# Layer 1's first set of tokens ranked a batch earlier, its experts ahead of the last batch's norm and logits

## The chip, the cores and the metric

One core of one Trainium2 chip runs the whole two-layer model in one launch. The metric is the time of an execution on the device, in microseconds, median over the runs shown. All arithmetic is float32, but for the small matrices of the ranking.

## The reference, cut to what matters

```python
# x: 8 batches x 512 tokens x 128 features; both layers: x += gate * part(layernorm(x) * scale + shift)
x = layer0(x)                                      # attention, then two of eight experts for each token
h = layernorm(x) * (1 + ca) + sa
x = x + ga * attention(h)                          # layer 1, within each batch
h = layernorm(x) * (1 + cb) + sb
indices = argmax(h @ Wr + br)                      # one of E = 8 experts for each token
for i in range(E):                                 # reference: every expert over every token, masked
    xi = h * (indices == i)
    out = out + relu(xi @ W1[i] + b1[i]) @ W2[i] + b2[i]
x = x + gb * out
```

The kernel computes each token with its own expert only; what the other seven experts add for a zeroed token is the same for all tokens and is folded into a bias row for each expert.

## The kernel before, in words

**Stages.** Layer 0's attention, layer 0's experts, layer 1's attention, layer 1's experts, in this order. In layer 1's attention the outer loop runs over batches `b` = 0 to 7 and the inner over four row tiles `j` = 0 to 3 of 128 tokens. Each engine has its own `body(L, b)`, with that engine's share written out by hand; engines meet at semaphores and each executes its own list strictly in order. A position in the order is written (b, j).

**After the attention of a batch**, its rows are normalised (`ln2_stats`, `deviations`, `moe_input` on VectorE, with a share on ScalarE for all but batch 7), written to `Hc`, copied to the big row table `R` by SyncE (`keep`, L443), transposed on TensorE (`post_tr`, L631), evacuated by ScalarE (`post`) and multiplied by the router (`router`, L641); VectorE takes the logits (`router_out`).

**Sets.** Tokens go to the experts in three sets: batches 0 to 3, batches 4 and 5, batches 6 and 7 (`SETS`). A set is ranked in numbered parts by `route(L, g, part)` on VectorE: 1 takes the logits, 2 finds the best expert, 3 hands TensorE a 0/1 matrix. TensorE counts with two small products (`ranks`, L658 and L659). Part 4 reads the counts (L1444 to L1447), part 5 makes each token's row number (`slot`, L1461, semaphore `slot_ready`), part 6 counts tiles for each expert (L1535 and on), part 7 writes a list with each tile's expert and place (L1496 to L1503, semaphore `route_done`). `ROUTE_AT` and `RANKS_AT` say where in the attention's order these stand.

**Scatter.** GpSimd then scatters the set's rows, 128 at a time, to the experts' regions in DRAM (`scatter`, L891): 16 pieces for the first set, 8 for each other. A row has 385 floats: normalised input, token number, gate row, residual. So the first set's scatter waits for its slots, for the kept rows, and for `gb_in`: the gate rows of all eight batches, which SyncE loads with one 256 KB transfer for each batch (`load_gate_rows`, L347), broadcast from one row of DRAM.

**Experts.** Layer 1 has 40 tiles of 128 rows, four to a `quad`: 8 tiles for the first set, 8 for the second, 24 for the last, which takes what is left of all. SyncE loads a tile's rows (L423) into a ring of eight buffers, and its first weight matrix (L391) into a ring of four (`fetch1`, four tiles each). TensorE does `x_tr(t + 2)` (L699), `up(t + 1)` (L707), `down(t)` (L714); ScalarE evacuates; VectorE forms the output rows (`expert_out`, L1588 to L1590); GpSimd scatters them to the output (`rows_out`, L913). A ring buffer is loaded again when `rows_out` of the tile eight before has landed. SyncE holds `fetch1(2)` and `fetch1(4)` behind `routed(1, s)`, which waits for the set's `route_done` and its scatter. Between come `pad_tails` (L432), which zero the row block behind each expert's region once the last set's slots are known:

```python
            routed(1, 0)
            sp.wait_ge(up_mm[0], BIAS + ALL[0])
            fetch1(0)
            keep(1, NB - 1)
            fetch1(1)
            routed(1, 1)
            fetch1(2)
            sp.wait_ge(slot_ready, 6)
            pad_tails(1, slice(0, 4))
            fetch1(3)
            pad_tails(1, slice(4, 8))
            routed(1, LAST)
```

`quad(L, q, between)` takes a list of functions; the n-th is run behind the quad's n-th tile on that engine.

Of the kernel before, what the change touches and what calls it, by code (L numbers as in the profile page):

```python
# [35 lines left out]
NB = 8  # L36
# [11 lines left out]
LAST = 2  # L48
# [17 lines left out]
BIAS = 4  # L66
# [6 lines left out]
RANKS_AT = [[(5, 2), (7, 2)], [(6, 2)]]  # L73
SP, PE, Activation, DVE = (mybir.EngineType.SP, mybir.EngineType.PE, mybir.EngineType.Activation, mybir.EngineType.DVE)
# [7 lines left out]
def adaln_kernel(nc, L0_attn_q, L0_attn_wq, L0_attn_wk, L0_attn_wv, L0_attn_wo,  # L82
# [15 lines left out]
    with ctx:  # L98
# [165 lines left out]
        hT2_ready = sem2("hT2_ready")  # L264
# [14 lines left out]
        xT_ready = sem2("xT_ready")  # L279
# [46 lines left out]
        def _(sp):  # L326
# [158 lines left out]
            for q in range(NB - 1):  # L485
                keep(1, q)
                if q in (3, 4):
                    for b in range(4 * q - 12, 4 * q - 8):
                        load_gate_rows(b)
            routed(1, 0)  # L490
            sp.wait_ge(up_mm[0], BIAS + ALL[0])
            fetch1(0)
            keep(1, NB - 1)
            fetch1(1)
            routed(1, 1)
# [16 lines left out]
        def _(pe):  # L512
# [148 lines left out]
            def body(L, b):  # L661

                for j in range(J):
                    n = 4 * b + j
                    if j == 1 and b >= 2:
                        post_tr(L, b - 2)
                    if j == 1 and b >= 1 and L == 0:
                        out_proj(b - 1, b - 2)
                    prob_tr(L, n)
                    if n + 3 < NB * J:  # L670
                        scores(L, n + 3)
                    if n >= 1:
                        prob_v(L, n - 1)
                    if j == 0 and (b - 1, 2) == RANKS_AT[L][0]:
                        pe.wait_ge(rank_read, 3 * L + 1)
                    if j == 0 and b + 1 < NB:
                        head_g(L, b + 1)
                    if j == 1 and b >= 2:
                        router(L, b - 2, b)
                    if (b, j) in RANKS_AT[L]:  # L680
                        ranks(L, RANKS_AT[L].index((b, j)))
                    if j == 2 and b + 1 < NB:
                        head_v(L, b + 1)
                    if j == 3 and b + 2 < NB:
                        head_tr(L, b + 2)
                    if L == 0 and (b, j) == (1, 2):
                        setup_experts()
# [51 lines left out]
            for L in (0, 1):  # L739
                NQ = ALL[L] // 4  # L740
# [25 lines left out]
                if L == 1:  # L766
                    ranks(1, 1)
                    post_tr(1, NB - 1)
                    router(1, NB - 1, NB)
                    pe.wait_ge(rank_read, 5)  # L770
                    ranks(1, LAST)
                x_tr(L, 0, 0)
                x_tr(L, 0, 1)
                up(L, 0, 0)
                pe.wait_ge(route_done, 3 * L + 1)

                if L == 1:
                    quad(1, 0)
                    quad(1, 1)
                    pe.wait_ge(route_done, 5)  # L780
                    quad(1, 2)
                    quad(1, 3)
                    pe.wait_ge(route_done, 6)
                    for q in range(4, NQ - 1):
                        quad(1, q)
                    quad(1, NQ - 1, last=True)
                    return
                def last_post():
                    pe.wait_ge(xT_ready[0], BIAS + 7)
                    post_tr(0, NB - 1)  # L790
                    pe.wait_ge(hT2_ready[0], BIAS + NB)

                quad(0, 0)
# [23 lines left out]
        def _(pool):  # L817
# [149 lines left out]
            for t in range(ALL[1]):  # L967
                rows_out(t)
                if t in (3, 7):
                    scatter(1, LAST, t // 4, 2)  # L970


        @block.scalar
        def _(act):
# [144 lines left out]
            for L in (0, 1):  # L1119
# [13 lines left out]
                if L == 0:  # L1133
                    squares(NB - 2)
                    setup(1)
                if L == 1:
                    post(1, NB - 1)
                x_out(L, 0, 0)
# [3 lines left out]
                if L == 1:  # L1142
                    quad(1, 1)
                    act.wait_ge(route_done, 5)
# [23 lines left out]
        def _(dve):  # L1168
# [438 lines left out]
            for L in (0, 1):  # L1607
# [13 lines left out]
                if L == 1:  # L1621
                    attn_out(NB * J - 1)
                    ln2_stats(1, NB - 1)
                    deviations(1, NB, True, False, False)
                    router_out(1, NB - 2)
                    moe_input(1, NB - 1)
                    route(1, 0, 6)
                    route(1, 0, 7)
                    route(1, 1, 4)
                    route(1, 1, 5)  # L1630
                    router_out(1, NB - 1)
                    for part in (1, 2, 3, 4, 5):
                        route(1, 2, part)
                    quad(1, 0, [lambda: route(1, 1, 6), lambda: route(1, 1, 7)])
                    quad(1, 1, [lambda: route(1, 2, 6), lambda: route(1, 2, 7)])
                    for q in range(2, NQ):
                        quad(1, q)
                    return
# [52 lines left out]
```

## Time and profile before

| | before |
|---|---|
| median of 3 runs (lowest, highest) | 571.4 us (570.39 to 574.49) |
| the profiled execution's own time | 572.4 us |
| its span, first to last instruction | 570.7 us |
| mean granted clock of TensorE | 0.943 |
| busy: PE (matmul) | 471.5 us, 83% |
| busy: DVE (VectorE) | 359.7 us, 63% |
| busy: ACT (ScalarE) | 317.9 us, 56% |
| busy: POOL (GpSimd) | 251.5 us, 44% |
| chain that ended last: PE, DVE, POOL, DMA, issue | 19%, 12%, 10%, 9%, 9% |

Layer 1's attention takes roughly 330 to 442 us of the span and its experts 456 to the end. The profile's busy shares are means over stages. In its tables, PE is TensorE's matrix products, PEld its weight loads, SPq SyncE's queue. A row of a timeline gives start, duration, engine, line, operation, output from inputs, shape and count, and in brackets the idle time before it with what ended that. In the chain of waits a row is one merged step: start, duration, what ran.

### The profile page before, as it was taken

The numbers are of one execution on the slowest core, as the hardware profiler recorded it, in microseconds if no ns is written. First come the engines' busy times: TensorE is split into PE (matmuls) and PEld (weight loads), VectorE is DVE, ScalarE is ACT, GpSimd is POOL, SyncE is SP. The second block draws the span as 40 slices with busy tenths as digits, with TensorE's granted clock in tenths as the row PEclk, the third lists the DMA queues.
The fourth block names the chain that finished last, engine by engine and source line by source line (L and its number), as shares of the span: only waits on it lengthen the run. The fifth ranks groups of instructions, "written<-read, shape, count | busy, mean of one in ns | idle before, by whom it ended". The sixth has DMA issues, their size and how long they took to land.

```text
span 570.7 us, 13042 instructions
## 1 busy us (share of the span) xinstructions
PE 471.5 (83%) x3333; PEld 402.4 (71%) x3334; DVE 359.7 (63%) x1423; ACT 317.9 (56%) x983; POOL 251.5 (44%) x289
## 2 busy tenths in 40 slices
PE   3879997986798789799999899898996259669992
PEld 1457775765698789799959767666775258569992
DVE  3688888798646771344116858999978847224441
ACT  1456776553556666566638676777664035346661
POOL 4141111057571077150463677775205656625442
PEclk9999999788879999999999989999999569889997
DMA  6099400012376578588967431221243398977870
GB/s 194 2 286 287 136 20 2 18 52 70 95 208 185 166 225 246 169 226 233 262 159 199 127 99 41 57 56 39 63 106 133 143 332 250 291 226 205 259 222 11
DMA packets 78256, 87.07 MB, mean 153 GB/s; under 512 B 9084, under 2 KB 57175, under 8 KB 78196
## 3 DMA queue, kind: packets, MB, share of 16 engines
q1 hardware_dynamic: 70772, 69.55, 42.0%
q0 software_dynamic: 7424, 16.81, 9.1%
q8 instruction: 26, 0.43, 0.3%
q14 instruction: 34, 0.28, 0.2%
HBM read 60.57 MB, written 22.08 MB: 145 GB/s over the span
## 4 chain that ended last, share of the span: by engine, by line
PE 19%; DVE 12%; POOL 10%; DMA 9%; issue 9%; SPq 1%; ACT 0%; POOLq 0%; ACTq 0%; DVEq 0%
PE ps_s L707 6%; PE ps_o L714 6%; POOL xs_scratch L891 5%; POOL yg L902 4%; DMA xt<-xs_scratch 3%; DMA out_dram<-probT,xt 3%; PE ps_s L594 2%; DVE acc L1370 2%; DVE stats L1271 1%; DVE negm L1338 1%; PE ps_o L612 1%; PE ps_a L699 1%; DMA xs_scratch<-pad 1%; DMA xs_scratch<-R,slot 1%; DVE R L1350 1%
## 5 line engine op out<-in xcount | busy, mean ns | idle before, releaser
L1092 ACT ACTIVATE V<-ps_s,b1T 128x128 f32<-128x128 f32 x448 | 128.2, 370 | 67.7 <-PE ps_s L707 67.5
L891 POOL DMA_INDIRECT xs_scratch<-R,slot x96 | 95.3, 993 | 103.2 <-DVE slot L1461 75.4
L714 PE MATMUL ps_o<-W,V 128*128 x896 | 121.8, 280 | 7.9 <-ACT V L1092 5.5
L707 PE MATMUL ps_s<-xT,W 128*128 128x128 f32 x896 | 124.6, 284 | 0.0
L714 PEld LDWEIGHTS ps_o<-W,V 128*128 128x128 f32 x896 | 111.0, 195 | 10.1 <-issue 9.7
L707 PEld LDWEIGHTS ps_s<-xT,W 128*128 128x128 f32 x896 | 114.5, 200 | 0.8 <-ACT V L1092 0.4
L612 PEld LDWEIGHTS ps_o<-V,probT 128*128 128x128 f32 x512 | 68.1, 195 | 29.8 <-issue 26.0
L902 POOL DMA_INDIRECT yg<-ys_scratch,yslot x64 | 63.3, 989 | 56.9 <-DMA ys_scratch<-yt 27.6
L1582 DVE TENSOR_TENSOR yt<-ps_o,B 128x128 f32<-128x128 f32 x72 | 20.7, 290 | 87.6 <-PE ps_o L714 62.3
L612 PE MATMUL ps_o<-V,probT 128*128 128x128 f32 x512 | 68.7, 278 | 1.9 <-ACT probT L979 1.9
L594 PE MATMUL ps_s<-hT,gT 128*128 128x512 f32 x128 | 68.0, 619 | 0.8 <-ACT gT L979 0.8
L913 POOL DMA_INDIRECT out_dram<-probT,xt x40 | 39.3, 984 | 48.4 <-DVE probT L1590 41.9
L979 ACT ACTIVATE xT<-ps_a 128x128 f32<-128x128 f32 x112 | 32.4, 289 | 49.9 <-PE ps_a L699 49.4
L1005 ACT ACTIVATE prob<-ps_s,negm 128x512 f32<-128x512 f32 x64 | 43.7, 684 | 26.1 <-DVE negm L1338 26.1
L1338 DVE TENSOR_REDUCE negm<-ps_s 128x1 f32<-128x512 f32 x64 | 43.8, 684 | 8.3 <-PE ps_s L594 7.5
L870 POOL TENSOR_TENSOR xn<-R,rdev 128x512 f32<-128x512 f32 x16 | 16.7, 1046 | 70.1 <-DVE nb L1301 70.1
L1588 DVE TENSOR_TENSOR probT<-ps_o,B 128x128 f32<-128x128 f32 x40 | 11.7, 291 | 55.2 <-PE ps_o L714 54.6
L979 ACT ACTIVATE probT<-ps_s 128x512 f32<-128x512 f32 x64 | 38.0, 594 | 12.7 <-PE ps_s L600 12.2
L600 PE MATMUL ps_s<-ident,prob 128*128 128x128 f32 x256 | 40.4, 282 | 3.3 <-ACT probT L979 3.3
L600 PEld LDWEIGHTS ps_s<-ident,prob 128*128 128x128 f32 x256 | 31.5, 149 | 5.4 <-ACT prob L1005 3.0
L631 PE MATMUL ps_a<-ident,Hc 128*128 128x128 f32 x64 | 11.7, 311 | 23.4 <-DVE Hc L1326 19.5
L631 PEld LDWEIGHTS ps_a<-ident,Hc 128*128 128x128 f32 x64 | 7.8, 155 | 31.7 <-DVE Hc L1326 23.8
(230 smaller groups left out, 684.8 us busy)
## 6 DMA issues: line engine op xcount, KB each, us to landing
W<-in_L_ffn_W_dram SPq DMA_DIRECT2D x112, 256.0 KB
xt<-xs_scratch SPq DMA_DIRECT2D x40, 192.5 KB, 3.7
prob<-xs_scratch SPq DMA_DIRECT2D x72, 64.0 KB
ys_scratch<-yt SPq DMA_DIRECT2D x36, 128.0 KB
R<-Hc SPq DMA_DIRECT2D x16, 256.0 KB, 2.7
R<-in_L_attn_q_dram SPq DMA_DIRECT2D x8, 256.0 KB, 4.0
R<-mod_scratch SPq DMA_DIRECT2D x8, 256.0 KB, 10.0
xs_scratch<-pad SPq DMA_DIRECT2D x1, 1540.0 KB, 10.6
```

The costliest lines, as they stand in the source:

```text
L594: mm(ps_s[:, n % 3, :], gT[:, b % 2, j * P:(j + 1) * P], hT[:, b % 2, :], start=True, stop=True).then_inc(s_mm[L], 1)
L600: last = tr(ps_p[:, 1, c * P:(c + 1) * P], prob[:, n % 2, c * P:(c + 1) * P], ident[:, :])
L612: last = mm(ps_o[:, n % 2, 0:D], probT[:, n % 2, c, :], V[:, b % 2, c, :], start=(c == 0), stop=(c == J - 1))
L707: last = mm(ps_s[:, r % 2, c * P:(c + 1) * P], W1[:, r, c * P:(c + 1) * P], xT[:, r % 2, :], start=True, stop=True)
L714: last = mm(ps_o[:, r % 2, 0:D], hTm[:, r % 2, c, :], W2[L][:, bass.ds(e, 1), c, :].rearrange("p a d -> p (a d)"), start=(c == 0), stop=(c ...
L891: g.indirect_dma_start(out=xs_d[L], out_offset=bass.IndirectOffsetOnAxis(ap=slot[L][:, COL[L][s] + c:COL[L][s] + c + 1], axis=0), in_=R[:, ...
L902: g.indirect_dma_start(out=yg[:, t % RING, k, :], out_offset=None, in_=ys_d[0:tiles_ * P, :], in_offset=bass.IndirectOffsetOnAxis(ap=yslot ...
L913: g.indirect_dma_start(out=out.rearrange("b s d -> (b s) d"), out_offset=bass.IndirectOffsetOnAxis(ap=xt1[:, t % 8, D:D + 1].bitcast(I32), ...
L979: return fn(out_, in_, ACT.Copy)
L1005: fn(prob[:, n % 2, :], ps_s[:, n % 3, :], ACT.Exp, bias=negm[:, k:k + 1], accum_out=rowsum[:, k:k + 1]).then_inc(exp_done[L], 1)
L1092: last = fn(hTm[:, r % 2, c, :], ps_s[:, r % 2, c * P:(c + 1) * P], ACT.Gelu if L == 0 else ACT.Relu, bias=b1T[L][:, bass.ds(e * HC + c, 1)])
L1338: v.tensor_reduce(negm[:, k:k + 1], ps_s[:, n % 3, :], AX.X, ALU.max, negate=True).then_inc(negm_ready[L], 1)
```

## The change

Six edits, all in layer 1:

- Ranking of the first set: parts 1 to 3 stand at (5, 2), `ranks` at (5, 3) behind `head_tr`, parts 4 and 5 at (6, 0), part 6 at (6, 1), part 7 at (6, 2). Before, part 1 stood at (5, 2), part 2 at (5, 3), part 3 at (6, 0), `ranks` at (6, 2), parts 4 and 5 at (6, 3), parts 6 and 7 after attention.
- TensorE's wait for `rank_read`, which guards the bank that `head_g` writes next, moves from batch 7 to batch 6.
- Gate rows: all eight loads behind the fourth `keep`; before, four behind the fourth and four behind the fifth.
- SyncE issues `fetch1(1)` ahead of batch 7's `keep`.
- Batch 7's norm, input and logits, and the second set's parts 6 and 7, stand between the outputs of tiles 0 to 5 on VectorE; the last set's parts 1 to 7 behind outputs 5 to 12. TensorE does batch 7's transposes and logits inside quad 1, and the last `ranks` inside quad 2; ScalarE evacuates the transposes inside quad 1.
- GpSimd scatters the last set's two halves behind output rows 7 and 9; before, behind 3 and 7.

```diff
-            [[(5, 2), (5, 2), (5, 3), (6, 0), (6, 3), (6, 3)],
+            [[(5, 2), (5, 2), (5, 2), (5, 2), (6, 0), (6, 0), (6, 1), (6, 2)],
              [(7, 2), (7, 2), (7, 3), (7, 3)]]]
-RANKS_AT = [[(5, 2), (7, 2)], [(6, 2)]]
+RANKS_AT = [[(5, 2), (7, 2)], [(5, 3)]]
...
                 keep(1, q)
-                if q in (3, 4):
-                    for b in range(4 * q - 12, 4 * q - 8):
+                if q == 3:
+                    for b in range(NB):
                         load_gate_rows(b)
             routed(1, 0)
             sp.wait_ge(up_mm[0], BIAS + ALL[0])
             fetch1(0)
+            fetch1(1)
             keep(1, NB - 1)
-            fetch1(1)
             routed(1, 1)
...
-                    if j == 0 and (b - 1, 2) == RANKS_AT[L][0]:
+                    if j == 0 and b - 1 == RANKS_AT[L][0][0]:
                         pe.wait_ge(rank_read, 3 * L + 1)
...
-                    if (b, j) in RANKS_AT[L]:
+                    if j == 2 and (b, j) in RANKS_AT[L]:
                         ranks(L, RANKS_AT[L].index((b, j)))
...
                     if j == 3 and b + 2 < NB:
                         head_tr(L, b + 2)
+                    if j == 3 and (b, j) in RANKS_AT[L]:
+                        ranks(L, RANKS_AT[L].index((b, j)))
...
                 if L == 1:
                     ranks(1, 1)
-                    post_tr(1, NB - 1)
-                    router(1, NB - 1, NB)
-                    pe.wait_ge(rank_read, 5)
-                    ranks(1, LAST)
...
+                def last_post():
+                    pe.wait_ge(xT_ready[L], BIAS + 7)
+                    post_tr(L, NB - 1)
+                    pe.wait_ge(hT2_ready[L], BIAS + NB)
+
+                def last_ranks():
+                    pe.wait_ge(rank_read, 5)
+                    ranks(1, LAST)
+
                 if L == 1:
                     quad(1, 0)
-                    quad(1, 1)
+                    quad(1, 1, [last_post, lambda: router(1, NB - 1, NB)])
                     pe.wait_ge(route_done, 5)
-                    quad(1, 2)
+                    quad(1, 2, [last_ranks])
...
                 rows_out(t)
-                if t in (3, 7):
-                    scatter(1, LAST, t // 4, 2)
+                if t in (7, 9):
+                    scatter(1, LAST, (t - 7) // 2, 2)
...
-                if L == 1:
-                    post(1, NB - 1)
...
-                    quad(1, 1)
+                    quad(1, 1, [lambda: post(1, NB - 1)])
...
                     attn_out(NB * J - 1)
-                    ln2_stats(1, NB - 1)
-                    deviations(1, NB, True, False, False)
-                    router_out(1, NB - 2)
-                    moe_input(1, NB - 1)
-                    route(1, 0, 6)
-                    route(1, 0, 7)
                     route(1, 1, 4)
                     route(1, 1, 5)
-                    router_out(1, NB - 1)
-                    for part in (1, 2, 3, 4, 5):
-                        route(1, 2, part)
-                    quad(1, 0, [lambda: route(1, 1, 6), lambda: route(1, 1, 7)])
-                    quad(1, 1, [lambda: route(1, 2, 6), lambda: route(1, 2, 7)])
-                    for q in range(2, NQ):
+                    router_out(1, NB - 2)
+                    quad(1, 0, [lambda: route(1, 1, 6), lambda: ln2_stats(1, NB - 1),
+                                lambda: deviations(1, NB, True, False, False), lambda: moe_input(1, NB - 1)])
+                    quad(1, 1, [lambda: route(1, 1, 7), lambda: (router_out(1, NB - 1), route(1, 2, 1)),
+                                lambda: (route(1, 2, 2), route(1, 2, 3))])
+                    quad(1, 2, [lambda: route(1, 2, 4), lambda: route(1, 2, 5), lambda: route(1, 2, 6)])
+                    quad(1, 3, [lambda: route(1, 2, 7)])
+                    for q in range(4, NQ):
                         quad(1, q)
```

## Rows read from the trace of the kernel before

**Rows 1.** Chain of waits, us, us, step: end of the first scatter to t39.
```profile
452.24 2.72 DMA xs_scratch<-R,slot
...
497.64 5.59 DMA xs_scratch<-pad
504.17 2.41 DMA xt<-xs_scratch
...
556.11 0.89 PE ps_o L714 x8
```

**Rows 2.** Timeline of GpSimd, 430 to 458: first pieces of two sets' scatters.
```profile
432.43 1.03 POOL L891 DMA_INDIRECT xs_scratch<-R,slot  x1 [18.82 <-DVE slot L1461]
...
455.26 0.97 POOL L891 DMA_INDIRECT xs_scratch<-R,slot  x1 [2.05 <-DVE slot L1461]
```

**Rows 3.** Timeline of SyncE's issues, 455 to 486.
```profile
456.03 0.37 SPq L423 DMA_DIRECT2D xt<-xs_scratch  x1
...
482.35 2.59 SPq L432 DMA_DIRECT2D xs_scratch<-pad  x4
```

**Rows 4.** Timeline of TensorE, 456 to 512: transpositions of t12 and t16.
```profile
492.82 0.47 PE L699 MATMUL ps_a<-ident,xt 128*128 128x128 f32 x1 [5.65 <-DMA xt<-xs_scratch]
...
506.62 0.47 PE L699 MATMUL ps_a<-ident,xt 128*128 128x128 f32 x1 [4.41 <-DMA xt<-xs_scratch]
```

**Rows 5.** Timeline of VectorE in attention: the first set's parts 2 to 5.
```profile
415.16 0.28 DVE L1401 TENSOR_REDUCE row<-score 128x16 f32<-128x128 f32 x1
...
419.25 0.22 DVE L1439 CAST Mb<-M 128x128 bf16<-128x128 f32 x1
...
429.09 0.28 DVE L1444 COPY tot<-ps_b 128x128 f32<-128x128 f32 x1
...
430.19 0.29 DVE L1447 TENSOR_TENSOR tot<-tot,ps_b 128x128 f32<-128x128 f32 x1
...
431.98 0.17 DVE L1461 CAST slot<-slotf 128x16 int32<-128x16 f32 x1
```

**Rows 6.** Timeline of TensorE in attention: batch 7's `head_g`, at (6, 0).
```profile
415.93 1.02 PE L576 MATMUL ps_b<-hT,A 128*128 128x512 f32 x2
```

**Rows 7.** Timeline of VectorE after attention: batch 7's statistics, parts 6 and 7.
```profile
442.08 0.87 DVE L1271 BATCH_NORM_STATS2 stats<-R 128x6 f32<-128x128 f32 x4
...
447.98 0.42 DVE L1535 TENSOR_TENSOR cmpt<-num,thr 128x256 f32<-128x256 f32 x1
...
452.29 0.17 DVE L1503 CAST eid<-sumf 128x8 int32<-128x8 f32 x1
```

**Rows 8.** View of line 347, gate rows: all eight; then the one issued at 406.4.
```profile
L347 SPq DMA_DIRECT2D R<-mod_scratch x8: 508/606/2074, 404.6 to 417.8; - x8
...
DMA to landing us min/median/max: 8.3/10.0/12.3
...
DMA to landing us min/median/max: 11.1/11.1/11.1
```

**Rows 9.** Timeline of VectorE, 456 to 502: last set's parts, outputs 0 and 12.
```profile
457.35 0.22 DVE L1444 COPY tot<-ps_s 128x64 f32<-128x64 f32 x1 [0.45 <-PE ps_s L659]
...
459.93 0.17 DVE L1461 CAST slot<-slotf 128x8 int32<-128x8 f32 x1
467.01 0.29 DVE L1588 TENSOR_TENSOR probT<-ps_o,B 128x128 f32<-128x128 f32 x1 [6.91 <-PE ps_o L714]
...
479.93 0.35 DVE L1496 TENSOR_TENSOR cmpt<-upto_t,iotaT 128x192 f32<-128x192 f32 x1
...
482.15 0.18 DVE L1503 CAST eid<-sumf 128x24 int32<-128x24 f32 x1
...
500.46 0.29 DVE L1588 TENSOR_TENSOR probT<-ps_o,B 128x128 f32<-128x128 f32 x1 [1.14 <-PE ps_o L714]
```

**Rows 10.** Timeline of TensorE after attention: batch 7's logits.
```profile
449.93 1.87 PE L641 MATMUL ps_b<-RW,hT 128*128 128x8 f32 x8 [0.69 <-ACT hT L979]
```

**Rows 11.** Windows: stretch, length, busy of PE, PEld, DVE, ACT, POOL, granted clock, DMA share, GB/s.
```profile
450.00:460.00 10.00, 2.54 (x11) 2.02 (x11) 8.29 (x40) 0.28 (x1) 6.42 (x7) 0.50 0.56 155
```

More of the change, by code:

```diff
@@ L787, in _ @@
                     return
[L788 to L791, printed above, removed]
                 quad(0, 0)
```

## The prediction, made before the change was run

> Tiles are counted t0 to t39: the first set (batches 0 to 3) fills t0 to t7, the second (4, 5) t8 to t15, the last (6, 7) t16 to t39.
>
> **What bounds the kernel now.** I read the chain of waits first. It leaves layer 1's attention at the indirect scatter of the first set, whose last piece lands at 454.96, and later runs through zeroing the region tails (in at 503.23) and the load of t16's rows at 504.17 [rows 1]. Behind that TensorE is dense: eight multiplications down take 0.89, as many up the same, a tile 1.9 with its transposition [rows 1]. So the stretch to explain ends where t16's rows arrive; 24 tiles follow either way.
>
> Then GpSimd's timeline: the first set's scatter starts at 432.43, when VectorE has its slots, and the second's at 455.26, again released by slots [rows 2]. Then SyncE's issues: the first expert load leaves at 456.03, 1.07 after the first scatter landed, and four tails take 2.59 to issue [rows 3]. Last TensorE: t12's and t16's rows are transposed at 492.82 and 506.62, both after a wait for a transfer [rows 4]. From the first load to t12 is 36.8, to t16 50.6. These two intervals are what the change must keep short.
>
> **The change part by part.**
>
> *Ranking earlier.* Parts 2 and 3 move into tile 2 of batch 5: the first of part 2's five instructions stands at 415.16, part 3's cast at 419.25 [rows 5]. Parts 4 and 5 took 429.09 to 432.15 (3.06), and TensorE was let go after the fourth of their instructions, at 430.48 (1.39) [rows 5]. They now stand at the end of batch 6's tile 0, where the cast was. Slots: 419.25 + 3.06 = 422.3, 9.9 sooner than 432.15.
>
> *The wait that moves with it.* TensorE must not write the next `gT` product into the bank that holds the ranks, so in batch 6 it waits for `rank_read` ahead of `head_g(7)`: from 415.93 [rows 6] to 419.25 + 1.39 = 420.6, 4.7 later. Behind it stand the fifth batch's transposes, the scores of batch 7 and its router; ScalarE's `gT` and VectorE's row maxima wait for them. Parts 6 and 7, which followed attention in 4.48 (447.98 to 452.46) [rows 7], now lie in batch 6 too. The end of attention is later by 0, if slack takes it all, to 9.2, if none does; the same wait a batch later falls away, and I take 4.
> What hides it: the scatter runs to about 445, and expert loads cannot start sooner. With the last row of attention at 442.1 [rows 7] + 4 and parts 4 and 5 of the second set behind it, VectorE is free by 450, 10 before its first expert output below. Past that margin each microsecond would count.
>
> *Gate rows.* All eight 256 KB loads now follow the fourth keep, at 404.6, and the scatter needs the last. Before, two groups of four took 8.3 to 12.3 each to land [rows 8]. The first group was in by 406.4 + 11.1 = 417.5, the second by 417.8 + 12.3 = 430.1.
> Lower bound: the eighth is issued by 412 and takes 8.3, so 420.3, before the slots. Upper bound: both groups one after the other, 12.9 + 14.2 after 404.6, 431.7. I take the spacing of landings: the first at 412.9, then 1.5 apiece in the first group and 2.0 in the second (from 424.2 at the earliest), so 412.9 + 7 x 1.75 = 425.2. It lies nearest the loads' own rows, and it binds instead of the slots. Batch 4's keep queues behind these loads; ScalarE needs its buffer only in batch 7.
> The Trainium skill, page "DMA: Bandwidth & Descriptors", section "Anatomy of one DMA — SWDGE (gpsimd) path", fits 2.0 us plus bytes over 436 GB/s to one DMA. By that estimate all eight would be in some 7 us after the first, and the sum would be that of rival 2; the trace disagrees, with 8.3 to 12.3 for 256 KB.
>
> *Start of the experts.* Scatter 425.3, landed 22.5 later (432.43 to 454.96), first load 1.07 behind: 448.9 instead of 456.03, **7.1 sooner**.
>
> *From the first load to t16.* Here VectorE's order changes most, and all of it lies on the path:
> - To its first expert output 11.0 (456.03 to 467.01) [rows 9]; this stays, as the second scatter again shares the DMA engines.
> - Then in series: outputs 0 to 4 at 0.98 each (three instructions like that at 467.01, some 0.33 apart), parts 6 and 7 of the second set, 4.5, and batch 7's statistics, deviations and two passes, 5.7 (442.08 to 447.98, less a copy): 15.1. Before, batch 7's 5.7 ran ahead of the experts. `route_done` 5 comes at 26.1.
> - SyncE stands at `routed(1, 1)`: 1.07 and t8's rows 2.41 more, 29.6. TensorE meanwhile waits in its order for batch 7's transposes; from batch 7's input to the end of its logits was 3.7 (448.1 to 451.80) [rows 10], at a granted clock of 0.50, the lower level of 1.2 GHz [rows 11], and a tile follows: about 29 to 30. Take 30.0.
> - Output 8 is 2.0 + 2 x 1.9 + 0.98 behind, 36.8. Part 4, output 9 and part 5 of the last set: 2.75 (457.35 to 460.10) [rows 9] + 0.98, 40.5. Only now are its slots ready; before, at 460.1, they lay ready long before use.
> - SyncE, which waits for slots ahead of `fetch1(3)`: registers 1.07, four tails 2.59, registers 1.07, 45.2. t12's rows stand behind four tails on the same queue: between 2.41 (rows alone) and 5.59 (a tail); I take 4.0, the middle. **t12 at 49.2 instead of 36.8.**
> - Output 12 ends 8.6 after t12's transposition (492.82 to 501.44), part 7 of the last set takes 2.4 (479.93 to 482.33) [rows 9], then 1.07 and 2.41: **t16 at 63.7 instead of 50.6.** The last scatter, behind output rows 0 to 9 on GpSimd, lands some 57 after the first load, and the tails about 60: neither ends last.
>
> The first set's outputs leave GpSimd sooner, as the last scatter now stands behind t7 and t9, not t3 and t7: t12's buffer is free early and the wait for t4's output row goes. What is late next is the slots.
>
> **Sum:** 13.1 longer from a start 7.1 sooner: t16 at 448.9 + 63.7 = 512.6, 6.0 later than 506.62. Against the profiled execution's 572.4 (span 570.7) that is 578.4; it lies 1.0 above the median of 571.4, so by the median **577.4**. Layer 0 keeps its order and costs nothing.
>
> **Rivals.** 1. *The early start carries through, faster.* If batch 7's chain fitted into VectorE's idle time between outputs, t16 would come 7.1 sooner: 564.3. For it: before, VectorE idled 6.91 ahead of the first output [rows 9]. Against: in program order that chain now stands behind output 1, and three releases to SyncE are behind it. It decides if the interval to t16 stays under 52.0, which makes 1%.
> 2. *The gate rows do not bind.* Slots at 422.3 set the scatter; first load 445.9, t16 3.0 later: 574.4, no difference. For it: the 8.3 may be mostly latency, shared by loads in flight. Against: the last of four was slower each time.
> 3. *The change does not bring the start forward.* Eight loads run at the rate of two groups: scatter at 431.7, first load 455.3, 12.4 later than before at t16: 583.8. For it: the upper bound above. Against: the second group's slow start, with the first nearly in, need not recur when they follow without a gap.
>
> **How the numbers follow.** Forecast 0.48, rival 1 0.18, rival 2 0.19, rival 3 0.15. A measurement of this kernel can tell about 1%, 5.7 us, from no change. The forecast sits on that edge: its own range is 573 to 581 (tail and row landings 1.6 either way, TensorE's clock 1, attention 1.5), so 0.20 of it is within 1%, 0.28 slower. Rival 2 is within 1% for 0.18. So faster 0.18, within 1% 0.38, slower 0.44. Range 567 to 584: it leaves out most of rival 1 and the far end of rival 3.
>
> **What would show it.** Slots of the first set near 422, its scatter starting some microseconds behind them and released by a transfer; `head_g(7)` near 421; the first expert load near 449; VectorE's batch-7 statistics between outputs 1 and 2; t8's rows behind `route_done` 5; tails issued some 41 after the first load; t12 and t16 at 498 and 513 with waits for transfers ahead of them. Wrong if the scatter starts at the slots (rival 2), at 430 or later (rival 3), or if t16 is transposed before 500 (rival 1).

## The result, and the profile after

The changed kernel takes 583.64 us (580.11 to 587.88, 4 runs) beside 570.89 for the kernel before in the same session (570.33 to 574.49, 4 runs): a ratio of 1.0201, interval 1.0149 to 1.0253. It is slower, by 1.5 to 2.5 per cent. The profiled execution was the slowest of the four, 587.88, with a span of 586.1 and a mean granted clock of 0.917.

The page of the changed kernel: first line, and busy time of TensorE and VectorE (us, share, instructions).

```profile
span 586.1 us, 13041 instructions
...
PE 481.0 (82%) x3333; PEld 411.2 (70%) x3334; DVE 359.7 (61%) x1423; ACT 318.2 (54%) x983; POOL 251.5 (43%) x289
```

VectorE does exactly as much work as before, TensorE is busy 9.5 us longer, at the lower mean clock. So what has grown is waiting, and TensorE's time at that clock. I follow the path in the order of time. VectorE's timeline, from the first set's slots to part 7 of the last set:

```profile
423.40 0.17 DVE L1461 CAST slot<-slotf 128x16 int32<-128x16 f32 x1
...
449.15 0.35 DVE L1350 SCALAR_TENSOR_TENSOR R<-ps_o,rinv,R 128x128 f32<-128x128 f32 x1
...
465.63 0.29 DVE L1588 TENSOR_TENSOR probT<-ps_o,B 128x128 f32<-128x128 f32 x1 [12.78 <-PE ps_o L716]
...
476.95 1.14 DVE L1326 SCALAR_TENSOR_TENSOR Hc<-Hc,rdev,MB 128x128 f32<-128x128 f32 x4
...
480.40 0.31 DVE L1503 CAST eid<-sumf 128x8 int32<-128x8 f32 x1
...
493.20 0.29 DVE L1588 TENSOR_TENSOR probT<-ps_o,B 128x128 f32<-128x128 f32 x1 [0.64 <-PE ps_o L716]
...
497.53 0.17 DVE L1461 CAST slot<-slotf 128x8 int32<-128x8 f32 x1
...
517.93 0.18 DVE L1503 CAST eid<-sumf 128x24 int32<-128x24 f32 x1
```

The slots come at 423.57, where before they came at 432.15 [rows 5]. The second line is the last row of attention; before, it stood here:

```profile
441.70 0.35 DVE L1350 SCALAR_TENSOR_TENSOR R<-ps_o,rinv,R 128x128 f32<-128x128 f32 x1
```

Next come the gate rows' loads, the scatter's pieces on GpSimd (first and last of the first set, first of the second), and two transfers from the chain of waits, the last piece's landing and the rows of t2:

```profile
L347 SPq DMA_DIRECT2D R<-mod_scratch x8: 508/1201/3703, 405.4 to 418.6; - x8
...
DMA to landing us min/median/max: 8.2/9.7/10.6
```

```profile
428.20 1.03 POOL L893 DMA_INDIRECT xs_scratch<-R,slot  x1 [13.72 <-DMA R<-Hc]
...
448.12 0.97 POOL L893 DMA_INDIRECT xs_scratch<-R,slot  x1 [0.30 <-issue]
453.04 0.96 POOL L893 DMA_INDIRECT xs_scratch<-R,slot  x1 [3.95 <-DVE slot L1461]
```

```profile
448.12 4.42 DMA xs_scratch<-R,slot
455.77 5.79 DMA xt<-xs_scratch
```

The scatter no longer starts at its slots, as it did before [rows 2], but 4.6 behind them. The profile names the kept rows as the releaser, but a wait for several semaphores is put down to one of them. The kept rows that the scatter waits for are those of batches 0 to 3; the last of them left at 404.76 and took 2.6, and batch 4's, which left at 419.11 and took 9.3, was in only after the scatter had started. The last gate load, issued at 418.6, took 8.8, so it landed at 427.4, 0.8 ahead of the scatter. Experiment f3 decides this below. The first expert load then leaves at 453.62, 2.4 sooner than before [rows 3]. SyncE's issues:

```profile
453.62 0.37 SPq L423 DMA_DIRECT2D xt<-xs_scratch  x1
...
481.62 0.34 SPq L423 DMA_DIRECT2D xt<-xs_scratch  x1
...
498.19 2.06 SPq L432 DMA_DIRECT2D xs_scratch<-pad  x4
501.70 0.35 SPq L423 DMA_DIRECT2D xt<-xs_scratch  x1
...
518.96 0.35 SPq L423 DMA_DIRECT2D xt<-xs_scratch  x1
```

These are the first load, then t8's rows, 0.9 behind `eid` at 480.71, the tails 0.5 behind the last set's slots, t12's rows behind the tails, and t16's rows 0.9 behind part 7. Each of the releases behind the first load is VectorE's. On TensorE (`head_g(7)`, batch 7's transposes, then the transpositions of t8, t12 and t16):

```profile
421.96 2.07 PE L576 MATMUL ps_b<-hT,A 128*128 128x512 f32 x2 [3.80 <-DVE tot L1447]
...
478.19 1.08 PE L631 MATMUL ps_a<-ident,Hc 128*128 128x128 f32 x4 [4.20 <-issue]
...
485.21 0.45 PE L701 MATMUL ps_a<-ident,xt 128*128 128x128 f32 x1
...
506.89 0.47 PE L701 MATMUL ps_a<-ident,xt 128*128 128x128 f32 x1 [11.85 <-DMA xt<-xs_scratch]
...
521.40 0.47 PE L701 MATMUL ps_a<-ident,xt 128*128 128x128 f32 x1 [5.35 <-DMA xt<-xs_scratch]
```

TensorE stands 11.85 ahead of t12, where before it stood 5.65 [rows 4]. From the first load t12 is 53.3 and t16 67.8 away; before, 36.8 and 50.6. So 17.2 longer from a start 2.4 sooner, 14.8 in this pair of profiles; from t16 to the end is 64.7 against 64.1 before.

The windows of the changed kernel (stretch, length, busy of PE, PEld, DVE, ACT, POOL, granted clock, DMA share, GB/s):

```profile
470.00:480.00 10.00, 4.75 (x33) 3.81 (x32) 9.06 (x43) 2.11 (x7) 3.35 (x4) 0.78 0.18 61
480.00:490.00 10.00, 10.00 (x51) 10.00 (x52) 2.57 (x11) 3.96 (x15) 1.70 (x2) 0.53 0.68 206
...
500.00:510.00 10.00, 3.11 (x16) 3.11 (x17) 0.00 (x0) 1.07 (x5) 7.56 (x9) 0.51 0.99 312
```

From 480 to 490 TensorE is busy without a gap, but at 0.53, almost all of it at the lower level, 1.2 GHz; in the stretch before, where it stood 4.20 for batch 7's input (ready at 478.09), it was busy for 4.75 of 10. From 500 to 510 VectorE does nothing at all, and TensorE starts only at 506.89, with t12's rows, while GpSimd scatters the last set and the DMA engines are busy for 0.99.

### The profile page after: what moved, and what is told of

The parts are those of the page before. It is cut to its first block, busy times and chain, and to the rows that moved or that the text cites. A ratio compares the mean times of both kernels' runs of the same rounds, so it can differ in the third digit from the quotient of the medians.

```text
span 586.1 us, 13041 instructions
## 1 busy us (share of the span) xinstructions
PE 481.0 (82%) x3333; PEld 411.2 (70%) x3334; DVE 359.7 (61%) x1423; ACT 318.2 (54%) x983; POOL 251.5 (43%) x289
## 4 chain that ended last, share of the span: by engine, by line
PE 21%; DVE 15%; DMA 8%; issue 8%; POOL 7%; SPq 1%; ACT 1%; POOLq 0%; DVEq 0%; ACTq 0%
PE ps_s L709 8%; PE ps_o L716 8%; DMA xt<-xs_scratch 4%; POOL yg L904 4%; POOL xs_scratch L893 2%; DVE negm L1338 2%; DVE stats L1271 2%; DVE acc L1370 1%; PE ps_a L701 1%; DMA out_dram<-probT,xt 1%; PE ps_s L594 1%; DMA xs_scratch<-R,slot 1%; DVE R L1350 1%; PE ps_o L612 1%; DVE mv L1274 1%
## 5 line engine op out<-in xcount | busy, mean ns | idle before, releaser
L893 POOL DMA_INDIRECT xs_scratch<-R,slot x96 | 95.1, 990 | 101.8 <-DVE slot L1461 60.6
L716 PE MATMUL ps_o<-W,V 128*128 x896 | 124.6, 284 | 9.4 <-ACT V L1094 5.6
L709 PE MATMUL ps_s<-xT,W 128*128 128x128 f32 x896 | 128.6, 290 | 0.0
L716 PEld LDWEIGHTS ps_o<-W,V 128*128 128x128 f32 x896 | 114.1, 199 | 11.9 <-issue 11.8
L709 PEld LDWEIGHTS ps_s<-xT,W 128*128 128x128 f32 x896 | 118.7, 206 | 0.6 <-ACT V L1094 0.2
L1582 DVE TENSOR_TENSOR yt<-ps_o,B 128x128 f32<-128x128 f32 x72 | 20.7, 291 | 88.5 <-PE ps_o L716 72.7
L600 PE MATMUL ps_s<-ident,prob 128*128 128x128 f32 x256 | 41.7, 289 | 1.4 <-ACT prob L1007 0.8
L701 PE MATMUL ps_a<-ident,xt 128*128 128x128 f32 x40 | 13.0, 325 | 28.0 <-DMA xt<-xs_scratch 27.3
```

The costliest lines, as they stand in the source:

```text
L600: last = tr(ps_p[:, 1, c * P:(c + 1) * P], prob[:, n % 2, c * P:(c + 1) * P], ident[:, :])
L709: last = mm(ps_s[:, r % 2, c * P:(c + 1) * P], W1[:, r, c * P:(c + 1) * P], xT[:, r % 2, :], start=True, stop=True)
L716: last = mm(ps_o[:, r % 2, 0:D], hTm[:, r % 2, c, :], W2[L][:, bass.ds(e, 1), c, :].rearrange("p a d -> p (a d)"), start=(c == 0), stop=(c ...
L893: g.indirect_dma_start(out=xs_d[L], out_offset=bass.IndirectOffsetOnAxis(ap=slot[L][:, COL[L][s] + c:COL[L][s] + c + 1], axis=0), in_=R[:, ...
```

## The experiments

Layer 0 runs some microseconds sooner or later from one profile to the next. The table therefore counts from the first gate load, which every kernel but e3 issues behind the same `keep` (at 404.58 before, 405.40 after). In its names A is the kernel after and B the kernel before. Each row is one profiled execution, and these lie at different places among their kernel's runs: the kernel after's 4.2 above its median, e4's 3.5 below. So a few microseconds between two rows are not by themselves a difference in time; times and ratios are taken from all runs.

| us after the first gate load | first scatter | first load | t8 | t12 | t16 |
|---|---|---|---|---|---|
| before | 27.9 | 51.5 | 73.0 | 88.2 | 102.0 |
| after | 22.8 | 48.2 | 79.8 | 101.5 | 116.0 |
| e1: A with B's tail | 22.7 | 46.9 | 72.7 | 87.3 | 101.2 |
| e2: B with A's tail | 27.9 | 51.5 | 82.6 | 103.7 | 118.2 |
| e4: A, t12's load first | 22.1 | 46.1 | 75.8 | 83.5 | 106.1 |
| f1: A, part 4 earlier | 23.7 | 47.6 | 77.4 | 98.9 | 113.7 |
| f2: A, VectorE's order | 23.3 | 46.9 | 69.8 | 89.9 | 105.0 |
| f3: A, gates 4 + 4 | 18.5 | 43.9 | 73.1 | 93.2 | 108.1 |
| f4: e1, tails ahead | 24.0 | 48.3 | 74.0 | 94.1 | 104.1 |
| g1: f4, gates 4 + 4, experts first | 18.1 | 41.8 | 66.6 | 85.9 | 95.1 |
| g3: g1 with B's tails | 18.1 | 42.1 | 66.9 | 80.7 | 96.2 |
| g2: B, tails ahead | 28.0 | 51.6 | 75.4 | 93.0 | 103.1 |

**The two halves: e1 and e2.** e1 keeps the earlier ranking and the gate rows and puts the tail back as it was: batch 7's norm, logits and the last set's parts 1 to 5 ahead of the first output.

```diff
-                    quad(1, 0, [lambda: route(1, 1, 6), lambda: ln2_stats(1, NB - 1),
-                                lambda: deviations(1, NB, True, False, False), lambda: moe_input(1, NB - 1)])
...
+                    ln2_stats(1, NB - 1)
+                    deviations(1, NB, True, False, False)
+                    router_out(1, NB - 2)
+                    moe_input(1, NB - 1)
...
+                    quad(1, 0, [lambda: route(1, 1, 6), lambda: route(1, 1, 7)])
+                    quad(1, 1, [lambda: route(1, 2, 6), lambda: route(1, 2, 7)])
```

> The changed kernel with the tail of the kernel before: batch 7's norm, transposes and logits, and the last set's parts 1 to 5, again ahead of the first expert output; last scatter behind t3 and t7; batch 7's keep ahead of the second load of four. The earlier ranking, the moved wait in batch 6 and the eight gate loads in a row stay. Theory (the loss is batch 7's chain standing behind expert outputs): first expert load near 453.6, t0's rows transposed only behind the last ranks at about 460, t16 within 2 of 506.6, time 569 to 573. Rival (the wait for rank_read in batch 6, which ends attention 7.5 later, and the late gate rows are the loss): t16 at 514 or later, time 577 to 584.

571.95, ratio 1.0011 (0.9977 to 1.0044): no difference, as the theory had it. TensorE's timeline of e1 shows the last set's `ranks`, behind a wait for VectorE's matrix, and the first transposition right behind it:

```profile
462.15 0.21 PE L658 MATMUL ps_s<-Mb,upper 128*128 128x64 bf16 x1 [2.20 <-DVE Mb L1445]
...
462.28 0.45 PE L701 MATMUL ps_a<-ident,xt 128*128 128x128 f32 x1
```

The first load left at 452.82, but t0 starts 9.5 later, because it stands behind batch 7 on TensorE. The start was 4.6 sooner than before by the table, and t0 is 2.2 later (56.4 against 54.2 after the first gate load). So the earlier ranking alone buys nothing: its gain is waited away in front of t0.

e2 is the other half: the order before for the ranking and the gate rows, with the changed tail.

```diff
-            [[(5, 2), (5, 2), (5, 2), (5, 2), (6, 0), (6, 0), (6, 1), (6, 2)],
+            [[(5, 2), (5, 2), (5, 3), (6, 0), (6, 3), (6, 3)],
...
-RANKS_AT = [[(5, 2), (7, 2)], [(5, 3)]]
+RANKS_AT = [[(5, 2), (7, 2)], [(6, 2)]]
```

> The other half: ranking and gate rows as in the kernel before (the first set's parts 6 and 7 behind attention, then the second set's 4 and 5), the changed tail. Theory: first expert load at 456 as before, but 66 to 68 from there to t16 instead of 50.6: t16 at 522 to 524, time 584 to 589, no better than the changed kernel. Rival (the early ranking is the loss): time 569 to 574.

586.58, ratio 1.0281 (1.0239 to 1.0322), as expected. From the first load to t16 is 66.7, with the start where it was before. The whole loss is in the tail; by the ratios the earlier start takes 0.8 of its 2.8 per cent back, though the two intervals just touch.

**What in the tail: f2, e4.** f2 changes VectorE's order alone: batch 7's chain and parts 6 and 7 of the second set stand ahead of the first output; TensorE, ScalarE, SyncE and GpSimd keep the changed order.

```diff
-                    quad(1, 0, [lambda: route(1, 1, 6), lambda: ln2_stats(1, NB - 1),
-                                lambda: deviations(1, NB, True, False, False), lambda: moe_input(1, NB - 1)])
-                    quad(1, 1, [lambda: route(1, 1, 7), lambda: (router_out(1, NB - 1), route(1, 2, 1)),
+                    ln2_stats(1, NB - 1)
+                    deviations(1, NB, True, False, False)
+                    moe_input(1, NB - 1)
+                    route(1, 1, 6)
+                    route(1, 1, 7)
+                    quad(1, 0)
+                    quad(1, 1, [lambda: None, lambda: (router_out(1, NB - 1), route(1, 2, 1)),
```

> The changed kernel with VectorE's order alone altered: batch 7's statistics, deviations and input and the second set's parts 6 and 7 ahead of its first expert output, where it idles 12.8; all else as changed. Theory (what stands between the outputs in VectorE's order is what lengthens the way to t16): t8's rows are fetched when their scatter is in and transposed about 7 sooner after the first load (24 instead of 31.6), slots of the last set, t12 and t16 with it; time 6 to 9 less than the changed kernel, 574 to 578. Rival (TensorE's order, with batch 7's transposes and logits inside the second quad, or the scatter behind t7 and t9, is the loss): 582 to 585.

575.16, ratio 1.0033 (1.0004 to 1.0063), as expected. VectorE's first output and TensorE's t16 in f2:

```profile
460.94 0.29 DVE L1588 TENSOR_TENSOR probT<-ps_o,B 128x128 f32<-128x128 f32 x1 [0.54 <-PE ps_o L716]
```

```profile
507.67 0.33 PE L701 MATMUL ps_a<-ident,xt 128*128 128x128 f32 x1 [4.90 <-DMA xt<-xs_scratch]
```

The 12.78 that VectorE idled ahead of its first output are filled: 0.54 is left, and the first output is no later. t16 comes 58.1 behind the first load instead of 67.8. By the ratios, 1.7 of the 2.0 per cent lost are this one order. The scatter behind rows 7 and 9 and `fetch1(1)` ahead of the keep, which f2 leaves in, were not tried alone.

e4 leaves VectorE's order and takes t12's load out from behind the tails and the wait for the last slots.

```diff
             fetch1(2)
+            fetch1(3)
             sp.wait_ge(slot_ready, 6)
             pad_tails(1, slice(0, 4))
-            fetch1(3)
             pad_tails(1, slice(4, 8))
```

> The changed kernel, SyncE loads t12 to t15 ahead of its wait for the last set's slots and the tails. Theory (three releases to SyncE stand in series, and slots holding t12 is one): t12's rows are transposed at 495 to 498 instead of 506.9. Then t16 waits for the last scatter, whose second half GpSimd issues until 510.5, in by 513.4, so t16 near 516.8 and time 4 to 5 less than the changed kernel, 578 to 580. If the scatter were not late next but only part 7 of the last set: t16 near 511, time 573. Rival (t12's wait is hidden): no difference, 582 to 585.

577.48, ratio 1.0134 (1.0085 to 1.0183), just under the 578 to 580 expected. TensorE's t12 and t16 in e4, then the last scatter's landing and t16's load in the chain of waits:

```profile
485.85 0.27 PE L701 MATMUL ps_a<-ident,xt 128*128 128x128 f32 x1
...
508.44 0.47 PE L701 MATMUL ps_a<-ident,xt 128*128 128x128 f32 x1 [14.17 <-DMA xt<-xs_scratch]
```

```profile
500.54 4.47 DMA xs_scratch<-R,slot
505.85 2.55 DMA xt<-xs_scratch
```

t12 comes 37.4 behind the first load, sooner than the 41 to 44 expected, and waits for nothing. But t16 then waits 14.17, for the last scatter, which still stands behind the late slots. Taking away the whole of t12's 11.85 gave 6.2 by the medians (583.64 to 577.48), 0.7 per cent by the ratios.

**What in the start: e3, f3, f1.** e3 spreads the gate loads, two behind each of the first four keeps.

```diff
-                if q == 3:
-                    for b in range(NB):
+                if q <= 3:
+                    for b in (2 * q, 2 * q + 1):
```

> The changed kernel, gate rows loaded two behind each of the first four keeps. Theory (the eight loads in a row hold the first scatter): the scatter starts within 0.6 of its slots, near 423.7 instead of 428.2, the first expert load near 449, each later step as much sooner: time 4 to 5 less than the changed kernel, 578 to 580. Rival (something else sets the first output, such as the second set's slots at 452.6 or its scatter beside the loads): the scatter starts earlier but t16 moves by under 1.5, time 582 to 585.

593.12, ratio 1.0391 (1.0350 to 1.0433): a miss of theory and rival alike, which both had it near or below the kernel after. The view of waits from 330 to 440, the landings of the gathers (`yg`) in the kernel after and then in e3, and GpSimd's first piece in e3:

```profile
ACT acc L1049 <- DMA yg<-ys_scratch,yslot: 9.9, 2, 5.1
```

```profile
DMA to landing us min/median/max: 2.5/2.9/4.1
...
DMA to landing us min/median/max: 2.5/2.7/9.9
```

```profile
433.21 1.03 POOL L893 DMA_INDIRECT xs_scratch<-R,slot  x1 [9.37 <-DVE slot L1461]
```

The scatter does start at its slots, so the gate rows no longer bind; but the slots themselves are 9.4 later than in the kernel after. ScalarE waited 9.9 us for layer 0's gathered rows, a wait that the kernel after does not have in this stretch, and one gather took 9.9 to land, where the slowest took 4.1 there. The loads were put where they meet those gathers: pairs were issued at 362.9 and 395.5, among them. That the meeting is the cause is read from this; no run takes it away by itself.

The Trainium skill, page "DMA: Bandwidth & Descriptors", section "Issuing engines are not separate DMA queues", says that transfers started by SyncE and by GpSimd run on the same 16 DMA engines and interleave; e3's 9.9 us agrees.

f3 puts four loads back behind the fifth keep and gives them a semaphore of their own, so that the first set waits for its own four only.

```diff
-                             .to_broadcast([P, J, D])).then_inc(gb_in, 16)
+                             .to_broadcast([P, J, D])).then_inc(gb_in if b < 4 else gb_in2, 16)
...
-                if q == 3:
-                    for b in range(NB):
+                if q in (3, 4):
+                    for b in range(4 * q - 12, 4 * q - 8):
...
-                    if L == 1 and s == 0:
-                        pool.wait_ge(gb_in, 16 * NB)
+                    if L == 1 and s < 2:
+                        pool.wait_ge((gb_in, gb_in2)[s], 16 * 4)
```

> The changed kernel with the gate loads four behind the fourth keep and four behind the fifth, as in the kernel before, on two semaphores, the first set's scatter waiting for the first four alone. Theory (eight loads in a row hold the scatter): it starts at its slots, near 423.6, 4.5 sooner; the first expert load near 449; time 4 to 5 less than the changed kernel, 578.5 to 580. Rival (what follows sets the time anyway, the second set's slots at 452.6 or its transfers): under 2 less, 581.5 to 585.

580.5, ratio 1.0127 (1.0057 to 1.0197). GpSimd's first piece in f3:

```profile
423.55 1.03 POOL L894 DMA_INDIRECT xs_scratch<-R,slot  x1 [9.37 <-DVE slot L1462]
```

Now the releaser is the slots. So in the kernel after it was the gate rows that held the scatter, and they cost it 4.3 (22.8 against 18.5 after the first gate load), all of which the first load keeps (48.2 against 43.9).

f1 moves part 4 of the first set's ranking from (6, 0) into (5, 3), so that TensorE is let go sooner in batch 6.

```diff
-            [[(5, 2), (5, 2), (5, 2), (5, 2), (6, 0), (6, 0), (6, 1), (6, 2)],
+            [[(5, 2), (5, 2), (5, 2), (5, 2), (5, 3), (6, 0), (6, 1), (6, 2)],
```

> The changed kernel with part 4 of the first set's ranking at (5, 3) instead of (6, 0), so that TensorE's wait for rank_read in batch 6 ends about 2.7 sooner. Theory (the late end of attention is hidden behind the first set's scatter): attention ends 2 to 3 sooner, the scatter still starts when the gate rows are in, the first expert load does not move, time within 2 of the changed kernel, 581.5 to 585.5. Rival (attention's delay reaches the end): as much less, 579.5 to 581.5.

581.71, ratio 1.0136 (1.0074 to 1.0198). TensorE's `head_g(7)` and VectorE's last row of attention in f1:

```profile
416.83 1.12 PE L576 MATMUL ps_b<-hT,A 128*128 128x512 f32 x2 [1.07 <-DVE tot L1447]
```

```profile
441.31 0.35 DVE L1350 SCALAR_TENSOR_TENSOR R<-ps_o,rinv,R 128x128 f32<-128x128 f32 x1
```

The wait falls from 3.80 to 1.07, and attention ends 38.3 after the first gate load instead of 43.8: the moved wait is what made attention longer. The first load hardly moves (47.6 against 48.2). Whether the attention's delay reaches the end is not settled: the time lies within what was expected of no effect, but the ratio is lower than the kernel after's, and the two intervals overlap.

**What the early ranking can be worth: f4, g1, g2, g3.** f4 is e1 with all eight tails issued ahead of t12's load.

```diff
             pad_tails(1, slice(0, 4))
-            fetch1(3)
             pad_tails(1, slice(4, 8))
+            fetch1(3)
```

> The kernel with the early ranking alone (571.95), all eight tails issued ahead of the load of t12 to t15, where SyncE stands waiting for an output buffer. Theory (t16 waits for tails that are issued late): t16 no longer waits for a transfer, 4 to 6 sooner: 566 to 568. Rival (the last scatter or t12's rows end last, or tails ahead of t12's rows on the queue delay t12): within 2 of 572.

570.15, ratio 0.9948 (0.9919 to 0.9978): half a per cent faster than before, less than the theory had and inside the rival's range. SyncE's tails in f4, then t12 and t16 on TensorE:

```profile
482.35 5.52 SPq L432 DMA_DIRECT2D xs_scratch<-pad  x8
```

```profile
498.14 0.47 PE L701 MATMUL ps_a<-ident,xt 128*128 128x128 f32 x1 [10.91 <-DMA xt<-xs_scratch]
...
508.15 0.27 PE L701 MATMUL ps_a<-ident,xt 128*128 128x128 f32 x1
```

t16 waits for nothing any more, but t12 waits 10.91, where e1's waited 4.96: its rows now stand behind eight tails. In the chains of waits its load takes 6.29, e1's 2.59. One wait was paid for with the other, by the rival's way.

The Trainium skill, page "DMA: Bandwidth & Descriptors", section "Queues, rings and completion order", says that each DMA engine takes the descriptors of one issuing queue in their order; t12's longer wait agrees.

g1 takes f4 with f1's part 4 and f3's gate rows, and lets the experts begin: t0, t1 and their first products stand ahead of batch 7's transposes and logits, and the last `ranks` go into quad 0.

```diff
-                    post_tr(1, NB - 1)
-                    router(1, NB - 1, NB)
-                    pe.wait_ge(rank_read, 5)
-                    ranks(1, LAST)
                 x_tr(L, 0, 0)
                 x_tr(L, 0, 1)
                 up(L, 0, 0)
+                if L == 1:
+                    pe.wait_ge(xT_ready[1], BIAS + 2)
+                    post_tr(1, NB - 1)
+                    pe.wait_ge(hT2_ready[1], BIAS + NB)
+                    router(1, NB - 1, NB)
...
-                    quad(1, 0)
+                    quad(1, 0, [last_ranks])
...
-                    for part in (1, 2, 3, 4, 5):
+                    for part in (1, 2, 3):
                         route(1, 2, part)
-                    quad(1, 0, [lambda: route(1, 1, 6), lambda: route(1, 1, 7)])
+                    quad(1, 0, [lambda: route(1, 1, 6), lambda: route(1, 1, 7), lambda: route(1, 2, 4), lambda: route(1, 2, 5)])
```

> The order of f4 (ranking of the first set after six batches, tail as before, all tails ahead of the load of t12 to t15), with part 4 in batch 5's last quarter, the gate rows split four and four behind keep(3) and keep(4), and on TensorE the transposes of t0 and t1 and their first products ahead of batch 7's transposes and logits; the last ranks move into the first quad, parts 4 and 5 of the last set behind its outputs 2 and 3. Theory (the start was gained, but the first products stood behind the last batch): the first product starts with its rows, at about F0 plus 5, and t16 comes 56 to 59 after a first load at 45 after the first gate load, so at about 101 to 104 after it against 102 before, less what the first quad gains; 560 to 567 us. Rival (the end is set by batch 7's routing, which does not move): t16 stays at 102 to 104, 569 to 573 us.

562.61, ratio 0.9840 (0.9792 to 0.9888): 1.1 to 2.1 per cent faster than before. GpSimd's first piece; t0, t12 and t16 on TensorE; VectorE's first output:

```profile
420.59 1.03 POOL L899 DMA_INDIRECT xs_scratch<-R,slot  x1 [9.04 <-DVE slot L1469]
```

```profile
446.82 0.47 PE L702 MATMUL ps_a<-ident,xt 128*128 128x128 f32 x1 [4.53 <-DMA xt<-xs_scratch]
...
488.34 0.48 PE L702 MATMUL ps_a<-ident,xt 128*128 128x128 f32 x1 [7.57 <-DMA xt<-xs_scratch]
...
497.56 0.27 PE L702 MATMUL ps_a<-ident,xt 128*128 128x128 f32 x1
```

```profile
458.13 0.29 DVE L1596 TENSOR_TENSOR probT<-ps_o,B 128x128 f32<-128x128 f32 x1 [1.56 <-PE ps_o L717]
```

t0 follows its rows, 2.5 behind the first load (9.5 in e1), batch 7's chain runs while those rows and products are under way, and right ahead of its first output VectorE stands for 1.56 only. t16 comes 95.1 after the first gate load; the theory had 101 to 104 less a gain in the first quad, so it came sooner than expected, 3.2 of it at the first load (41.8 for 45), and the rival (batch 7's routing sets the end) falls. Which of g1's edits brings how much was not taken apart, but for the tails, in g3:

```diff
             pad_tails(1, slice(0, 4))
-            pad_tails(1, slice(4, 8))
             fetch1(3)
+            pad_tails(1, slice(4, 8))
```

> As g1, but with four tails ahead of the load of t12 to t15 and four behind it, as before. If in f4 the rows of t12 were late behind the tails, t12 comes 3 to 4 sooner than in g1, and t16 then waits for the last scatter; the time is within 2 us of g1's.

565.37, ratio 0.9884 (0.9844 to 0.9923). t12 and t16 in g3:

```profile
482.86 0.33 PE L702 MATMUL ps_a<-ident,xt 128*128 128x128 f32 x1 [2.54 <-DMA xt<-xs_scratch]
...
498.38 0.48 PE L702 MATMUL ps_a<-ident,xt 128*128 128x128 f32 x1 [5.12 <-DMA xt<-xs_scratch]
```

t12 comes 5.2 sooner than in g1 (3 to 4 expected) and t16 1.1 later, behind a wait. In the chain of waits that wait is for a tail, landing at 494.96, and not for the last scatter, as expected. The time is 2.8 above g1's, where within 2 was expected. The intervals of g1 and g3 overlap, so which order of the tails is better is not told apart here.

g2 is the kernel before with f4's edit of the tails alone.

> The kernel before, with one edit: all eight tails ahead of the load of t12 to t15. If the half per cent that f4 gained lies in the order of the tails alone, this gives 567 to 570 us. If it needs the earlier start of the ranking, it stays at 570 to 572 us.

571.29, ratio 0.9981 (0.9948 to 1.0015): no difference. t12 waits 8.43 there instead of 5.65, and t16 not at all. So the tails alone are worth nothing that can be measured.

Taking the moved wait away altogether, with the ranks in another bank, was not tried.

## Why the prediction came out as it did

"Slower" was its likeliest sign, by the mechanism that it named, but 577.4 was too low by 6.2. 583.64 lies outside the forecast's own 573 to 581; that it lies inside 567 to 584, at the very end of what the rivals had widened, is luck. Against its own profiled execution it forecast 578.4 and the changed kernel's took 587.88, which is 4.2 above that kernel's median. The 9.5 between them divide into 4.7 at the first load, 4.1 between it and t16, and 0.6 behind t16. Of the 4.7, 0.8 is layer 0's, by the first gate load.

- **Slots and the moved wait: right.** 423.57 for 422.3 and 421.96 for 420.6, in a profile in which the first gate load is 0.8 later.
- **End of attention: the size was off.** 449.15 instead of 441.70, so 7.5 later for a forecast of 4, inside its bounds of 0 to 9.2. The cover named for it was there: the scatter ran on to 452.5 in any case, and VectorE still idled 12.78 ahead of its first output. f1 confirms the cause; a small effect on the end stays open.
- **Gate rows: the right binding, the wrong size. This step failed.** The prediction said that the last gate row would bind, and f3 shows that it did. It put the eight landings 1.75 apart, the first at 412.9 and the last at 425.2, with the scatter right on it, and took the eighth load as issued by 412. The first landed at 413.6 and the others 1.97 apart on the mean, the last at 427.4, and the scatter started 0.8 behind, at 428.20, inside the bounds. The eight were issued over 13.2 us, to 418.6, a single one taking up to 3.70. A sign of this stood in [rows 8], where one issue took 2.07 us.
- **The scatter's length: taken as unchanged, and it was not.** 22.5 became 24.3 (428.20 to 452.54), most of it in the last piece, which landed in 4.42 instead of 2.72; why, no run shows. Together with the step above the first load left at 453.62 for 448.9. On this term rival 3, with 455.3, was nearer than the forecast.
- **From the first load to t16: the steps were right, the sum 4.1 short.** First output +12.0 (forecast 11.0), batch 7's input +24.5 (23.4 by its sum), `eid` +27.1 (26.1), t8 +31.6 (30.0), output 8 +40.5 (36.8), last slots +44.1 (40.5), t12 +53.3 (49.2), t16 +67.8 (63.7). The largest single miss is from t8 to output 8: 8.9 instead of 6.8, since two groups of eight multiplications took 1.91 each in a stretch at a granted clock of 0.53, where the forecast took 0.89 from the dense stretch. TensorE had just stood 4.20 for batch 7, and the clock behind that was not priced.
- **Rival 1 falls** for this kernel: the interval was far above 52. e1 shows a second reason which the prediction had not seen: with the order of before, the earlier start is lost as well, in front of t0. g1 shows what carrying it through takes.
- **Rival 2 falls** by the scatter's start 4.6 behind its slots. The estimate worked out from the Trainium skill's page "DMA: Bandwidth & Descriptors" falls with it, since the loads took 8.2 to 10.6 each; the page's fit is of transfers issued from GpSimd, and these are SyncE's. **Rival 3** gives the time that was measured, 583.8, but not by its own way: the start was 2.4 sooner, not 0.7, and the interval was longer than it took.

## What to carry to other kernels

Work that releases a queue belongs where its engine would idle in any case, which is found by reading the bracket in front of the first instruction of the next stage: here 12.78 us stood empty ahead of VectorE's first output while three releases waited behind the outputs. An earlier start pays only if every engine's order lets the first work through (e1 against g1). A group of loads on which one semaphore waits is priced by the issue and the landing of the last of them, not by the landings of the first.

## What the runs showed of the hardware

Issuing was itself slow: of the eight gate loads, 256 KB each, broadcast from one row, SyncE's issue took 508 ns at the least, 1201 at the median and 3703 at the most, so that the keep queued behind them left at 419.11 only, and took 9.3 to land, where the other keeps took 2.6 to 3.1 before. Beside such loads other transfers came late: in e3, which puts them there, ScalarE waited 9.9 us for layer 0's gathered rows. Why the issue stalls no run here shows. Neither was expected at this size.
